# Attention stage of a one-core vision block: inputs split three eighths of a unit ahead of mixing, scores one eighth sooner, features in the first six eighths and values in the last two

## The chip, the cores and the metric

The kernel runs on one core of one Trainium2 chip. The metric is the device time of one execution in microseconds (us). Engines are named as in the profile: PE is TensorE (matmuls and transposes), ACT is ScalarE, DVE is VectorE, POOL is GpSimd, and SP is the engine that here only issues DMAs (SPq in the rows).

## The reference, cut to what matters

Sixteen sequences of 512 tokens with 256 channels pass a token mixer, an attention block with linear attention, and a mixture of experts. Only the first two are touched. In the attention block, per head (16 heads of 64):

```python
h = einsum('bhid,oi,od->bho', x, weighted_sum, weight)      # mixing
q = phi((h @ wq).reshape(b, s, H, DH), proj)                # phi = elu(.@proj) + 1
k = phi((h @ wk).reshape(b, s, H, DH), proj)
v = (h @ wv).reshape(b, s, H, DH)
kv   = kv + k_t[..., :, None] * v_t[..., None, :]           # running sums, causal
out  = einsum(q_t, kv) / (einsum(q_t, ksum) + 1e-6)
x    = x + out @ wo
```

The kernel computes this in chunks of 128 tokens: inside a chunk as masked scores (k times q) times values, and the chunks before as q times the running sums. Every operand is a pair of 16-bit numbers, a high part and a low part, and a product takes three matmuls (high by high, low by high, high by low).

## The kernel before, in words

`attention_phase` works in units of 256 tokens, half a sequence; there are 32 units (`UNITS`). A unit holds two chunks, and its program is cut into eight slots (`unit`, `for s in range(8)`): slot s works on chunk c = 2h + s // 4 and head group g = s % 4. All engines run the same list of steps in the same order (`run`), each with its own code for a step, and meet by semaphores. So a step that stands earlier in the list stands earlier on every engine and on SP's queue of DMAs. Each engine is strictly in order.

In each slot of unit u stand, in this order: the early use of a big bank (below), `outputs` (chunk c, group g), `turn` (transposes an output of two slots earlier), the finish of the early use, `scores` of some quad of heads, `outputs_split`, the late use, `sums`, `keys`, `scores_split`, `sums_split`, then the steps for inputs, and the finish of the late use.

- The big banks pF0 and pF1 are used in turn by thirteen uses per unit, listed slot by slot in `DENSE`: eight feature groups f0 to f7 and four value groups v0 to v3 of unit u+1, and the projection p0 of unit u-1. The first entry of a slot is the early use, the second the late one. A use waits until the use two before it has been read.
- A feature group is 12 matmuls, then on ACT a relu and an exponential (L768, L772), on DVE a sum and a cast to the high part `hi` (L869, L874), on POOL the low part `lo` (L965), and then SP moves both to where the scores read them (`phi` in the SP block). `FEAT_ORDER` makes the even groups f0, f2, f4, f6 queries, which take 8 DMAs of 64 KB (L507, L508, L516, L517, into qdh and qdl), and the odd groups keys, which take 4 (L510, L519, into ks). `hi` has four buffers and `lo` two, so the low part of group n waits until the DMAs of group n-2 have landed.
- `scores(i, c, q)` computes quad q of chunk c on PE (L628), DVE masks it into `sm`, ACT makes `sh`, and POOL (even q, L971) or DVE (odd q, L902) makes `sl`. For an even chunk, quad 0 waits for the DMAs of f0 to f3 of its unit and quad 2 for those of f4 to f7 (`all_moved`). `outputs` of group g = 0 needs quads 0 and 1, of g = 2 quads 2 and 3. Before, a slot computes the quad that lies two slots ahead.
- `split(far, k)` makes the 16-bit pair of piece k of the inputs of unit u+3: ACT makes xh, POOL xl (L959), and SP then loads the next unit's piece into the same place (`load`, L483; it waits for xh and xl). `mixed(far, k)`, the 12 matmuls L543 to L545 into pM, stands in slots 4 to 7. Before, piece 0 is split in slot 3 and piece k+1 right behind `mix` k.
- Norm statistics of unit u+2 stand in slots 0 to 2 (`mean`, `centre`, `var`, `rstd`, `x0`, `normed`), and the residual of unit u-1 behind p0 in slot 2 (POOL L991, two stores on SP, L491 and L493).

In the last units no unit lies ahead, so first the inputs and then the features drop out. The stages behind attention (from about 1575 us on) are not touched.

Of the kernel before, what the change touches and what calls it, by code (L numbers as in the profile page):

```python
# [28 lines left out]
XS = XK // 2  # L29
# [6 lines left out]
FEAT_ORDER = (0, 4, 1, 5, 2, 6, 3, 7)  # L36


DENSE = ((("f", 0),), (("f", 1), ("f", 2)), (("p", 0), ("f", 3)), (("v", 0), ("v", 1)), (("f", 4),),
         (("f", 5), ("f", 6)), (("f", 7), ("v", 2)), (("v", 3),))  # L40
LAST_BANK = 1
TURNS = 6 * CH - 2
AHEAD = 4
# [21 lines left out]
def after(u, n):  # L65

    return u[0] + (u[1] + n) // 2, (u[1] + n) % 2
# [27 lines left out]
def attention_phase(nc, io, w1_w, w2_w, mlp_loaded):  # L95
# [4 lines left out]
    with ExitStack() as ctx:  # L100
# [223 lines left out]
        def run(engine, steps):  # L324


            def step(name, *args):
                if name in steps:
                    steps[name](*args)

            def use(u, what, bank, before):


                kind, n = what
                if kind == "p":
                    step("project", after(u, -1), bank, before)
                elif kind == "f":
                    step("features", after(u, 1), n, bank, before)
                else:
                    step("values", after(u, 1), n, bank, before)  # L340

            def finish(u, what, bank):
                if what[0] == "f":
                    step("phi", after(u, 1), what[1], bank)
                elif what[0] == "p":
                    step("project_read", after(u, -1), bank)
                    step("residual", after(u, -1))

            def real(u):
                return u[0] < SEQS  # L350

            def mixed(u, k):
                step("mix", u, k)
                if k < XS - 1:
                    step("split", u, k + 1)
                else:
                    step("h", u)

            def normed(u):
                step("mean", u)  # L360
                step("centre", u)
                step("var", u)
                step("rstd", u)
                step("x0", u)
                step("normed", u)

            def dense(turn, first, last):


                slots, n = [], turn % 2  # L370
                before = {n: ("v", VALS - 2, 1), 1 - n: ("v", VALS - 1, 1)}
                for s in range(8):
                    uses = [], []
                    for place, (kind, k) in enumerate(DENSE[s]):
                        if not ((kind == "p" and first) or (kind != "p" and last)):
                            uses[place].append(((kind, k), n % 2, before[n % 2]))
                            before[n % 2] = (kind, k, 0)
                        n += 1
                    slots.append(uses)
                return slots  # L380

            def unit(u, start=False, last=False):


                i, h = u
                slots = dense(h, start, last)
                ahead, far = after(u, 2), after(u, 3)
                for s in range(8):
                    c, g = 2 * h + s // 4, s % 4
                    early, late = slots[s]  # L390

                    summed = (c, g - 2) if g >= 2 and c < CH - 1 else (c - 1, g + 2) if g < 2 and c > 0 else None

                    if g < 2:
                        quad = (i, c, g + 2)
                    elif c < CH - 1:
                        quad = (i, c + 1, g - 2)
                    else:
                        quad = None if last else (i + 1, 0, g - 2)
                    if s == 2 and real(ahead):  # L400
                        step("x0", ahead)
                        step("normed", ahead)
                    for what in early:
                        use(u, *what)
                    step("outputs", i, c, g)

                    if g >= 2:
                        step("turn", i, c, g - 2)
                    elif c > 0:
                        step("turn", i, c - 1, g + 2)  # L410
                    elif not start:
                        step("turn", i - 1, CH - 1, g + 2)
                    for what in early:
                        finish(u, *what[:2])
                    if quad is not None:
                        step("scores", *quad)
                    step("outputs_split", i, c, g)
                    if s == 1 and real(ahead):
                        step("var", ahead)
                        step("rstd", ahead)  # L420
                    for what in late:
                        use(u, *what)
                    if summed is not None:
                        step("sums", i, *summed)
                    if g in (1, 2) and c < CH - 1:
                        step("keys", i, c, g - 1)
                    if quad is not None:
                        step("scores_split", *quad)
                    if summed is not None:
                        step("sums_split", i, *summed)  # L430
                    if s == 0 and real(ahead):
                        step("mean", ahead)
                        step("centre", ahead)
                    if s == 3 and real(far):
                        step("split", far, 0)
                    if s >= 4 and real(far):
                        mixed(far, s - 4)
                    for what in late:
                        finish(u, *what[:2])

            step("split", (0, 0), 0)
            for k in range(XS):
                mixed((0, 0), k)
            normed((0, 0))
            step("split", (0, 1), 0)
            slots = dense(-1, True, False)
            for s in range(8):
                for what, bank_no, before in slots[s][0] + slots[s][1]:
                    use((0, -1), what, bank_no, before)
                    finish((0, -1), what, bank_no)  # L450
                if s < XS:
                    mixed((0, 1), s)
                elif s == 4:
                    normed((0, 1))
            step("split", (1, 0), 0)
            for k in range(XS):
                mixed((1, 0), k)
            for q in range(2):
                step("scores", 0, 0, q)
                step("scores_split", 0, 0, q)  # L460
            unit((0, 0), start=True)
            unit((0, 1))
            for i in range(1, SEQS - 1):
                unit((i, 0))
                unit((i, 1))
            unit((SEQS - 1, 0))
            unit((SEQS - 1, 1), last=True)
            step("turn", SEQS - 1, CH - 1, 2)
            step("turn", SEQS - 1, CH - 1, 3)
            step("project", (SEQS - 1, 1), LAST_BANK, ("p", 0, 1))  # L470
            step("project_read", (SEQS - 1, 1), LAST_BANK)
            step("residual", (SEQS - 1, 1))
# [4 lines left out]
        def _(sp):  # L477
# [53 lines left out]
            for k in range(XS):  # L531
                load((0, 0), k)
            run(sp, dict(split=split, phi=phi, residual=residual))
            sp.wait_ge(x1_stored, 16 * UNITS)
            sp.wait_ge(hx_stored, 16 * UNITS)
# [4 lines left out]
        def _(pe):  # L540
# [147 lines left out]
            def turn(i, c, g):  # L688
# [6 lines left out]
                for part, src in enumerate((oh, ol)):  # L695
                    for f in range(2):
                        w = 2 * part + f
                        mm = pe.transpose(pT[:, w * P:(w + 1) * P], src[:, n % 2, f * P:(f + 1) * P], ident[:, :])  # L698
                mm.then_inc(turned, 1)

            run(pe, dict(mix=mix, mean=mean, var=var, features=features, values=values, scores=scores, keys=keys,
                         outputs=outputs, sums=sums, turn=turn, project=project))

        @block.scalar
        def _(act):
# [109 lines left out]
            def sums_split(i, c, g):  # L815
# [5 lines left out]
                                     ACT.Copy).then_inc(kvh_ready, 1)  # L821

            run(act, dict(outputs=outputs, split=split, h=h, centre=centre, rstd=rstd, normed=normed, features=features, values=values,
                          scores_split=scores_split, turn=turn, outputs_split=outputs_split,
                          sums_split=sums_split))
# [1365 lines left out]
```

## Time and profile before

| what | us |
|---|---|
| median of 3 runs | 2545.34 (2538.14 to 2553.37) |
| the profiled execution's own time | 2542.18 |
| its span, first to last instruction | 2540.4 |
| PE / DVE / ACT / POOL busy | 2215.7 / 1784.6 / 1524.6 / 1467.8 |
| mean granted TensorE clock | 0.964 of full speed |

The profiled execution lies 3.2 us under the median. A matmul's row shows its latency (0.27 us for 256 columns), while a stream of them starts one every 0.11 us, so durations of PE are taken between the starts of rows. SP does not count as busy in the table of the page, but its DMA issues have rows of their own in the view by time.

### The profile page before, as it was taken

Reading aid. Unit: us, or ns where it says so; the run is one execution under the profiler, and the core shown is the slowest. Engines: PE = TensorE matmul, PEld = TensorE weight load, DVE = VectorE, ACT = ScalarE, POOL = GpSimd, SP = SyncE. Lnnn points to the kernel's source line nnn. Section 1 sums busy time; section 2 is a strip of 40 time slices with the busy share of each in tenths; the row PEclk is TensorE's granted clock in tenths of the full one; section 3 lists DMA queues with packets and bytes.
Section 4 is the critical chain, followed back from the end, with each engine's and each line's share of the span. In section 5 each row is a group of like instructions: output and inputs, shape, how many; then the busy total and the mean of one; then the engine's idle time right before and its main releaser. Section 6 shows DMA issues by size and latency. Waiting matters only on the chain. (4 is left out here: it accounts for less than half of the span.)

```text
span 2540.4 us, 64867 instructions
## 1 busy us (share of the span) xinstructions
PE 2215.7 (87%) x24112; PEld 1732.1 (68%) x24112; DVE 1784.6 (70%) x3983; ACT 1524.6 (60%) x2890; POOL 1467.8 (58%) x1449
## 2 busy tenths in 40 slices
PE   3799999999989899999999986799999999994764
PEld 2577777778778777777778775466666666662653
DVE  3477777777777777777777775478788887874443
ACT  3476676676766676667667664556566565651322
POOL 1466666575666666656657654035646555556676
PEclk8899999999999999999999998899999999997897
DMA  3344444344454343434433333111212111100775
GB/s 112 97 119 113 122 123 124 104 131 122 105 132 124 100 105 102 108 99 105 110 101 104 89 87 112 40 60 45 82 43 83 45 60 52 40 22 22 166 139 72
DMA packets 323208, 236.43 MB, mean 93 GB/s; under 512 B 40345, under 2 KB 288141, under 8 KB 322896
## 3 DMA queue, kind: packets, MB, share of 16 engines
q1 hardware_dynamic: 286640, 197.30, 28.6%
q0 software_dynamic: 23808, 21.74, 4.9%
q10 hardware_dynamic: 12448, 13.24, 1.6%
q8 instruction: 195, 3.19, 0.5%
q14 instruction: 117, 0.96, 0.1%
HBM read 73.32 MB, written 82.58 MB: 61 GB/s over the span
## 5 line engine op out<-in xcount | busy, mean ns | idle before, releaser
L965 POOL TENSOR_TENSOR lo<-z,hi 128x512 f16<-128x512 f32 x256 | 306.1, 1196 | 342.8 <-DVE hi L874 328.5
L1850 POOL DMA_INDIRECT slot_dram<-xt,slot_u x256 | 267.0, 1043 | 77.4 <-issue 77.4
L543 PE MATMUL pF<-nh,qk_h 128*128 128x256 f16 x1024 | 282.7, 276 | 7.5 <-DVE nl L862 4.4
L545 PE MATMUL pF<-nl,qk_h 128*128 128x256 f16 x1024 | 282.6, 276 | 0.0
L544 PE MATMUL pF<-nh,qk_l 128*128 128x256 f16 x1024 | 282.6, 276 | 0.0
L789 ACT ACTIVATE sh<-sm 128x512 f16<-128x512 f32 x256 | 159.5, 623 | 106.3 <-DVE sm L895 106.2
L984 POOL TENSOR_TENSOR kvl<-kvacc,kvh 128x260 f16<-128x260 f32 x192 | 157.4, 820 | 77.2 <-ACT kvh L820 77.1
L869 DVE SCALAR_TENSOR_TENSOR z<-pF,z 128x512 f32<-128x512 f32 x256 | 174.9, 683 | 24.6 <-ACT z L772 22.2
L768 ACT ACTIVATE z<-pF 128x512 f32<-128x512 f32 x256 | 150.4, 587 | 69.6 <-PE pF L545 69.6
L543 PE MATMUL pM<-xh,tok_h 128*128 128x256 f16 x512 | 141.3, 276 | 53.9 <-POOL xl L959 53.3
L895 DVE TENSOR_TENSOR sm<-pS,mask 128x512 f32<-128x512 f32 x256 | 174.5, 681 | 17.2 <-PE pS L629 16.9
L977 POOL TENSOR_TENSOR ol<-on,oh 128x256 f16<-128x256 f32 x256 | 171.9, 672 | 24.4 <-ACT oh L812 24.4
L874 DVE CAST hi<-z 128x512 f16<-128x512 f32 x256 | 174.7, 682 | 8.8
L543 PE MATMUL pO<-vh,sh 128*128 128x65 f16 x1024 | 120.5, 194 | 57.1 <-issue 48.2
L796 ACT ACTIVATE ot<-pT 128x512 f16<-128x512 f16 x256 | 149.3, 583 | 33.1 <-PE pT L698 32.9
L628 PE MATMUL pS<-qdh,ks 128*128 128x128 f16 x1024 | 143.6, 221 | 29.1 <-DMA ks<-lo 28.2
L772 ACT ACTIVATE z<-z 128x512 f32<-128x512 f32 x256 | 161.4, 630 | 8.1
L812 ACT ACTIVATE oh<-on 128x256 f16<-128x256 f32 x256 | 105.5, 412 | 96.9 <-DVE on L927 94.0
L1838 POOL TENSOR_TENSOR xt<-xn,xt 128x512 f16<-128x512 f32 x32 | 40.0, 1269 | 208.5 <-ACT xt L1521 208.5
L2100 POOL DMA_INDIRECT out_rows<-yb,xg x80 | 126.7, 1583 | 58.3 <-ACT yb L2045 33.0
L919 DVE TENSOR_SCALAR dn<-pO 128x4 f32<-128x4 f32 x256 | 39.9, 156 | 170.0 <-PE pO L545 169.7
L959 POOL TENSOR_TENSOR xl<-w_w,xh 128x512 f16<-128x512 f32 x128 | 147.9, 1158 | 18.1 <-ACT xh L719 18.1
(298 smaller groups left out, 8494.2 us busy)
## 6 DMA issues: line engine op xcount, KB each, us to landing
w_w<-in_x SPq DMA_DIRECT2D x128, 256.0 KB, 3.0
qdh<-hi SPq DMA_DIRECT2D x512, 64.0 KB, 2.1
qdl<-lo SPq DMA_DIRECT2D x512, 64.0 KB, 2.1
ks<-hi SPq DMA_DIRECT2D x256, 64.0 KB, 2.1
ks<-lo SPq DMA_DIRECT2D x256, 64.0 KB, 2.1
slot_dram<-blank ACTq DMA_DIRECT2D x8, 1360.0 KB, 7.1
xg<-slot_dram SPq DMA_DIRECT2D x40, 272.0 KB, 3.2
x_dram<-x SPq DMA_DIRECT2D x32, 256.0 KB, 2.4
```

The costliest lines, as they stand in the source:

```text
L543: pe.matmul(out, wh, mh, start=first, stop=False, skip_group_check=True)
L544: pe.matmul(out, wl, mh, start=False, stop=False, skip_group_check=True)
L545: return pe.matmul(out, wh, ml, start=False, stop=last, skip_group_check=True)
L772: nc.scalar.activation(z[:, s, :, :], z[:, s, :, :], ACT.Exp, scale=-1.0, bias=-math.log(PHI_DOWN)).then_inc(e_ready, 1)
L789: nc.scalar.activation(sh[:, q, :, :], sm[:, n % 2, :, :], ACT.Copy).then_inc(sh_ready, 1)
L869: nc.vector.scalar_tensor_tensor(z[:, s, :, :], pF[bank_no][:, :].rearrange("p (b n) -> p b n", b=2), 0.0, z[:, s, :, :], ALU.max, ALU.add ...
L874: nc.vector.tensor_copy(hi[:, n % MOVES, :, :], z[:, s, :, :]).then_inc(fh_ready, 1)
L895: nc.vector.tensor_tensor(sm[:, n % 2, :, :], pS[:, :].rearrange("p (a b) -> p a b", b=P), mask[:, :].unsqueeze(1).broadcast_to([P, 4, P]) ...
L965: nc.gpsimd.tensor_tensor(lo[:, n % 2, :, :], z[:, units(w, FEATS, n) % ZS, :, :], hi[:, n % MOVES, :, :], ALU.subtract).then_inc(fl_ready, 1)
L977: nc.gpsimd.tensor_tensor(ol[:, n % 2, :], on[:, n % 2, :, :].rearrange("p a b -> p (a b)"), oh[:, n % 2, :], ALU.subtract).then_inc(ol_re ...
L984: nc.gpsimd.tensor_tensor(kvl[:, heads, :], kvacc[:, heads, :], kvh[:, heads, :], ALU.subtract).then_inc(kvl_ready, 1)
L1850: nc.gpsimd.indirect_dma_start(io["slot_dram"], bass.IndirectOffsetOnAxis(slot_u[:, i % XT, c, k:k + 1], 0), xt[:, i % XT, c, :], None, bo ...
```

## The change

Four things change, and no instruction's size does.

1. `DENSE`: the uses of the big banks are dealt to the slots anew. Before they were f0 | f1 f2 | p0 f3 | v0 v1 | f4 | f5 f6 | f7 v2 | v3; now f0 f1 | f2 | p0 | f3 f4 | f5 | f6 f7 | v0 v1 | v2 v3.
2. Scores: a slot computes the quad three slots ahead instead of two.
3. Splits: piece s-1 of unit u+3 is split in slot s, for slots 1 to 4, three slots before its `mix`.
4. The lead-in before the first unit follows: the four splits of a unit stand before its mixing, and three quads are computed instead of two.

```diff
-DENSE = ((("f", 0),), (("f", 1), ("f", 2)), (("p", 0), ("f", 3)), (("v", 0), ("v", 1)), (("f", 4),),
-         (("f", 5), ("f", 6)), (("f", 7), ("v", 2)), (("v", 3),))
+DENSE = ((("f", 0), ("f", 1)), (("f", 2),), (("p", 0),), (("f", 3), ("f", 4)), (("f", 5),),
+         (("f", 6), ("f", 7)), (("v", 0), ("v", 1)), (("v", 2), ("v", 3)))
...
             def mixed(u, k):
                 step("mix", u, k)
-                if k < XS - 1:
-                    step("split", u, k + 1)
-                else:
+                if k == XS - 1:
                     step("h", u)
...
-                    if g < 2:
-                        quad = (i, c, g + 2)
+                    if g == 0:
+                        quad = (i, c, 3)
                     elif c < CH - 1:
-                        quad = (i, c + 1, g - 2)
+                        quad = (i, c + 1, g - 1)
                     else:
-                        quad = None if last else (i + 1, 0, g - 2)
+                        quad = None if last else (i + 1, 0, g - 1)
...
-                    if s == 3 and real(far):
-                        step("split", far, 0)
+                    if 1 <= s <= XS and real(far):
+                        step("split", far, s - 1)
...
-            for q in range(2):
+            for q in range(3):
                 step("scores", 0, 0, q)
                 step("scores_split", 0, 0, q)
```

PE's queue, from the last feature group of a unit (f7) to the quad that needs it (the pS row that waits for moved0 to moved3). Before, f7 is early in slot 6 and the quad is in slot 0 of the next unit:

```order
L543 MATMUL pF<-nh,qk_h 128x256 [waits f_ready]
...
L628 MATMUL pS<-qdh,ks 128x128 [waits moved3,moved2,sm_ready,moved1,moved0]
...
L543 MATMUL pF<-wv_h,nh 128x512 [waits f_ready]
...
L543 MATMUL pM<-xh,tok_h 128x256 [waits xl_ready,xh_ready]
...
L543 MATMUL pF<-nh,qk_h 128x256 [waits vl_ready,nl_ready,nh_ready]
...
L698 MATMUL pT<-ident,oh 128x128 [waits ol_ready,oh_ready,turn_read]
...
L628 MATMUL pS<-qdh,ks 128x128 [waits moved3,moved2,sm_ready,moved1,moved0]
```

Now, with f7 late in slot 5 and the quad in slot 7:

```order
L543 MATMUL pF<-nh,qk_h 128x256 [waits f_ready]
...
L543 MATMUL pM<-xh,tok_h 128x256 [waits xl_ready,xh_ready]
...
L543 MATMUL pF<-wv_h,nh 128x512 [waits f_ready]
...
L628 MATMUL pS<-qdh,ks 128x128 [waits sm_ready]
...
L543 MATMUL pF<-wv_h,nh 128x512 [waits vl_ready]
...
L698 MATMUL pT<-ident,oh 128x128 [waits ol_ready,oh_ready,turn_read]
...
L628 MATMUL pS<-qdh,ks 128x128 [waits moved3,moved2,sm_ready,moved1,moved0]
```

The first quad that waits for moved DMAs (quad 0) has gone ahead of f7 and quad 2 has come nearer: slot 7's v3 and mixing and the next unit's f0 no longer lie before it.

SP's queue around the group f4, the first of the four groups that quad 2 needs. Before (the ks rows are f3, then a load, f4, a load, f5):

```order
L510 DMA ks<-hi 64x2x256 [waits fh_ready]
...
L519 DMA ks<-lo 64x2x256 [waits fl_ready]
...
L483 DMA w1_w<-in_x 128x512 [waits xl_ready,xh_ready]
L507 DMA qdh<-hi 64x2x256 [waits fh_ready]
...
L516 DMA qdl<-lo 64x2x256 [waits fl_ready]
...
L483 DMA w1_w<-in_x 128x512 [waits xl_ready,xh_ready]
L510 DMA ks<-hi 64x2x256 [waits fh_ready]
```

Now the stores of the residual and two loads stand around f3, and f5 follows f4 with nothing between:

```order
L491 DMA x0_dram<-x0 128x2x256 [waits x1_ready1]
L493 DMA h_dram<-hT 128x2x256 [waits hx_ready1]
L483 DMA w1_w<-in_x 128x512 [waits xl_ready,xh_ready]
L510 DMA ks<-hi 64x2x256 [waits fh_ready]
...
L483 DMA w1_w<-in_x 128x512 [waits xl_ready,xh_ready]
L507 DMA qdh<-hi 64x2x256 [waits fh_ready]
...
L516 DMA qdl<-lo 64x2x256 [waits fl_ready]
...
L510 DMA ks<-hi 64x2x256 [waits fh_ready]
```

One load still stands right ahead of f4's DMAs; behind f4 there is one load left up to f7, where there were two.

## Rows read from the trace of the kernel before

**Rows 1.** Busy time per stretch of the steady part: PE, PEld, DVE, ACT, POOL, clock, DMA.

```profile
400.00:1400.00 1000.00, 916.87 (x12145) 782.80 (x12144) 758.74 (x1564) 690.86 (x1406) 643.05 (x673) 1.00 0.43 111
```

**Rows 2.** Waits of PE in 400 to 1400 us: total, times, longest.

```profile
PE pO L543 <- issue: 33.4, 22, 1.8
PE pM L543 <- POOL xl L959: 25.0, 43, 1.9
PE pS L628 <- DMA ks<-lo: 18.6, 18, 2.6
```

**Rows 3.** PE by time: slot 4's wait, 22 units apart (start, length, engine, operation).

```profile
413.84 0.19 PE L543 MATMUL pO<-vh,sh 128*128 128x65 f16 x1 [1.64 <-issue]
...
1431.02 0.19 PE L543 MATMUL pO<-vh,sh 128*128 128x65 f16 x1 [1.63 <-issue]
```

**Rows 4.** PE by time, one unit from f4 (slot 4) to quad 2.

```profile
732.17 0.27 PE L543 MATMUL pF<-nh,qk_h 128*128 128x256 f16 x1
...
735.39 0.19 PE L543 MATMUL pO<-vh,sh 128*128 128x65 f16 x1 [1.39 <-issue]
...
737.05 0.27 PE L543 MATMUL pM<-xh,tok_h 128*128 128x256 f16 x1 [0.23 <-POOL xl L959]
...
738.36 0.27 PE L543 MATMUL pF<-nh,qk_h 128*128 128x256 f16 x1
...
741.07 0.27 PE L543 MATMUL pF<-nh,qk_h 128*128 128x256 f16 x1
...
744.15 0.27 PE L543 MATMUL pF<-nh,qk_h 128*128 128x256 f16 x1
...
749.46 0.38 PE L543 MATMUL pF<-wv_h,nh 128*128 128x512 f16 x1
...
751.71 0.22 PE L628 MATMUL pS<-qdh,ks 128*128 128x128 f16 x1
...
753.51 0.27 PE L543 MATMUL pM<-xh,tok_h 128*128 128x256 f16 x1 [1.19 <-POOL xl L959]
...
759.45 0.22 PE L628 MATMUL pS<-qdh,ks 128*128 128x128 f16 x1 [2.58 <-DMA ks<-lo]
```

**Rows 5.** DVE by time: the low part of quad 1, ahead of slot 4's outputs.

```profile
734.50 0.69 DVE L902 TENSOR_TENSOR sl<-sm,sh 128x512 f16<-128x512 f32 x1
```

**Rows 6.** SP by time: DMA issues of f4, load, f5, load, f6, f7.

```profile
737.91 0.59 SPq L507 DMA_DIRECT2D qdh<-hi  x1
...
747.64 0.54 SPq L483 DMA_DIRECT2D w_w<-in_x  x1
748.22 0.59 SPq L507 DMA_DIRECT2D qdh<-hi  x1
...
754.71 1.25 SPq L519 DMA_DIRECT2D ks<-lo  x2
```

**Rows 7.** PE by time: slots 5, 6 and 7 of a first half.

```profile
691.92 0.27 PE L543 MATMUL pF<-nh,qk_h 128*128 128x256 f16 x1
...
703.95 0.38 PE L543 MATMUL pF<-wv_h,nh 128*128 128x512 f16 x1
```

**Rows 8.** SP, then PE, by time: f7's last issues and quad 2 elsewhere.

```profile
662.91 1.25 SPq L519 DMA_DIRECT2D ks<-lo  x2
...
665.88 0.22 PE L628 MATMUL pS<-qdh,ks 128*128 128x128 f16 x1 [0.49 <-DMA ks<-lo]
```

**Rows 9.** PE by time behind another wait for DMAs.

```profile
852.87 0.22 PE L628 MATMUL pS<-qdh,ks 128*128 128x128 f16 x1 [2.37 <-DMA ks<-lo]
...
854.44 0.42 PE L543 MATMUL pF<-nh,qk_h 128*128 128x256 f16 x1
...
857.00 0.26 PE L543 MATMUL pO<-vh,sh 128*128 128x65 f16 x1
```

**Rows 10.** Busy time per stretch, columns of rows 1: behind that wait, and behind rows 4's.

```profile
854.00:858.00 4.00, 4.00 (x34) 2.96 (x33) 1.09 (x4) 1.98 (x4) 1.47 (x2) 0.57 0.42 101
760.00:764.00 4.00, 4.00 (x46) 3.55 (x45) 2.53 (x6) 2.86 (x6) 1.85 (x3) 1.00 0.41 100
```

More of the change, by code:

```diff
@@ L439, in unit @@
                         finish(u, *what[:2])
-            step("split", (0, 0), 0)
             for k in range(XS):
+                step("split", (0, 0), k)
                 mixed((0, 0), k)
             normed((0, 0))
-            step("split", (0, 1), 0)
+            for k in range(XS):
+                step("split", (0, 1), k)
             slots = dense(-1, True, False)
@@ L454, in run @@
                     normed((0, 1))
-            step("split", (1, 0), 0)
             for k in range(XS):
+                step("split", (1, 0), k)
                 mixed((1, 0), k)
-            for q in range(2):
+            for q in range(3):
                 step("scores", 0, 0, q)
```

## The prediction

> **What bounds the kernel now.** I read the busy times by stretch first. In the steady part of attention, 400 to 1400 us, PE is busy 916.9 of 1000 us, the next engine, DVE, 759, and the granted clock is full [rows 1]. So PE sets the pace, and what can be won there is its idle time, 83.1 us. Two rows of the same wait 22 units apart (1431.02 and 413.84) give 46.24 us per unit of 256 tokens [rows 3]; PE's own work is 91.7% of that, 42.4 us, and 3.8 us are waits.
>
> The view of waits says which [rows 2]. Over 21.6 units: 33.4 us before outputs in slot 4, 1.55 per unit; 25.0 before a mixing that waits for POOL's xl, 1.16 per unit; 18.6 before scores that wait for the DMAs of ks, 0.86 per unit. About 0.3 per unit is small change. The first is labelled "issue", but outputs of an even group wait for quads 0 and 1, and DVE's low part of quad 1 ends at 735.19, just ahead of the start at 735.39 [rows 4, 5]: scores two slots ahead are too late there.
>
> Third I read SP's queue by time. It is no engine of the busy table, yet from f4's first issue (737.91) to f7's last (754.71 plus 1.25, so 755.96) it issues one DMA behind the other, 18.05 us for f4, a load, f5, a load, f6, f7 [rows 6]. The 12 issues of f6 and f7, 748.22 to 755.96, are 0.645 us each. Quad 2 of the next unit starts on PE at 759.45, after 2.58 us of waiting for them [rows 4]. So there is a second chain, nearly as long as PE's own: f4 on PE, SP's 24 issues, landing, quad 2. From f4's first matmul at 732.17 to the scores it takes 27.3 us here, and only because PE loses 1.39, 0.23 and 1.19 us on the way is the wait at its end as short as it is.
>
> **What the change removes.** Scores one slot sooner give `sl` of quad 1 a whole slot, over 4 us, where 1.4 to 1.6 were missing: the 1.55 go. Splits three slots ahead of mixing: xl missed by 0.23 to 1.19 us [rows 4], so the 1.16 go too. Splits do the same number of instructions on ACT, POOL and SP, only in slots 1 to 4. PE's work stays at 42.4 per unit. If nothing else happened, this were 2.7 us per unit.
>
> **What it moves against itself.** Quad 2 goes from slot 0 of the next unit to slot 7, while f4 goes only from early in slot 4 to late in slot 3. All the DMAs of f4 to f7 must now fit between those. PE's way, free of waits, in pieces [rows 4]:
> - f4 and the sums behind it: from f6 (741.07) to slot 6 (744.15) are 3.08 for features, sums and mixing; less 1.3 for a mixing (12 matmuls) and a small gap, 1.7.
> - slot 4: 738.36 less 732.17, less the waits 1.39 and 0.23: 4.57.
> - slot 5: 744.15 less 738.36: 5.79. Slot 6: 749.46 less 744.15: 5.31; it now has v0 and v1 for f7 and v2, and six matmuls of 512 columns are as long as twelve of 256.
> - slot 7 up to the scores: 751.71 less 749.46: 2.25.
>
> That is 19.6. In the other kind of unit slots 5 and 6 also hold keys and sums, 12.03 in place of 11.10 [rows 7], so 20.5; the mean is 20.1.
>
> SP's way, from f4's first matmul:
> - until SP issues f4. Nearest row: f6, today a late use behind an early one with POOL's xl and a load between, as f4 will be. Its first matmul is at 741.07 and its first issue at 748.22: 7.15 [rows 4, 6]. Today's f4, an early use with nothing before it on SP, takes 5.74 (732.17 to 737.91); that is the lower bound, since f3's four issues and a load now stand in front of it. Upper bound: POOL has the residual, xl, f3's low part and quad 2's `sl` in its queue just there, so one more of its 1.2 us items: 8.4. I take 7.15, the row of the same pattern.
> - 24 issues at 0.645: 15.5.
> - the one load left within it: 747.64 to 748.22, 0.6.
> - issues that get stretched: today 18.05 less 15.5 and two loads, 1.4; with one load half of it, 0.7 (0 to 1.4).
> - landing, from the last issue's end to the scores: 664.16 to 665.88 is 1.7 [rows 8], 755.96 to 759.45 is 3.5 [rows 4, 6]. Most waits are under 1 us, so the short one is the usual case: 2.0.
>
> Together 25.95 (23.5 to 29.4). Less 20.1 this leaves a wait of 5.9 us in every unit in slot 7 (3.5 to 9.3). The waits that vanish don't shorten it: PE just arrives sooner. Behind the waiting scores stand v3, mixing and all of the next unit, and no other engine has work to hand PE. SP's queue gets emptier in slots 6 and 7, which helps nobody.
>
> Smaller edits. `var` in slot 1 waits for ACT's square, which now has f1's relu and exponential and `sh` before it; PE has f2 and an outputs in between, so 0 to 0.5, within the 0.3 of small change. A value group in early place makes DVE wait for ACT in slots 6 and 7, as v0 and v3 do now: PE has a slot of room, nothing. POOL's low part of f6 must wait for f4's DMAs to land; what is behind it on POOL (`ol`, `sl`, `kvl` of slot 5) is needed in slot 7 or later, where PE waits anyway: nothing beyond the bound above. The lead-in waits for f7's DMAs a little sooner than it did: nothing.
>
> **The clock.** A long wait has a second price. Behind the wait of 2.37 us at 852.87 the granted clock is 0.57 over 854 to 858, which is mostly the lower level of 1.2 GHz, and the matmuls from 854.44 to 857.00 take 2.56 us [rows 9, 10]; the same twelve at 2.4 GHz take 1.3. Behind the 2.58 us at 759.45 the clock stays at 1.00 [rows 10]. So at 2.5 us it happens sometimes; at 5.9 us I expect it in nearly every unit. Price: 1.25 us for one feature group; some of the slow time falls inside the wait, some reaches further matmuls; I take 1.2 (0 to 3).
> The Trainium skill (TensorE: Matmul & The Clock Gate, Part 1: The HAM clock gate) says the array runs at half rate after an idle stretch and is released by sustained activity; by that rule each such wait is paid twice. The trace shows it at 852.87 and not at 759.45.
>
> **The sum.** Per unit 42.4 + 5.9 + 0.3 + 1.2 = 49.8, against 46.2 before: 3.6 us more. Some 30 of the 32 units have features of a next unit to wait for: 108 us. The last units have none, and sooner scores give back about 1.5 each there: 3 less. So 105 on the profiled execution's 2542.2, which stands 3.2 under the median of the runs shown: 2647; I say 2645.
>
> **The rivals.**
> - *The chain costs no more than the waits it replaces.* SP starts f4 at today's 5.7 us, since POOL is better spaced with xl out of slots 5 and 6, no issue is stretched, landing is 1.7: wait 3.5, too short to lower the clock much. 42.4 + 3.5 + 0.3 = 46.2: no change in the units, 3 us won at the end, 2539. For it: POOL's xl is gone from just before the mixings. Against: f3, a load and f4 now come within one slot. It decides where f4's start on SP comes under 6 us. Chance 0.12.
> - *The wait is there, but the clock holds*, as at 759.45. 48.6 per unit, 2.4 more, times 30, less 3: 2611. Chance 0.26.
> - *POOL becomes part of the chain.* f3 to f7 come in three slots with only two buffers for `lo`, so POOL stops for f4's landing and the stop reaches `kvl` and the start of f7; wait 8.0 and a lowered clock: 52, times 30: 2713. For it: POOL already waits for DVE and DMAs in turn. Against: SP is the slower of the two in that stretch. Chance 0.12.
> - Mine: 0.50.
>
> The main case alone gives 2615 to 2680 (wait 5.0 to 7.0). With the second case and part of the others the range is 2575 to 2700. A change within 0.5% (about 13 us) is what a measurement of this kernel can't tell from none. The first rival lies half there and half below: same 0.06, faster 0.06, slower 0.88.
>
> **What the profile after would show.** Right: "pS L628 <- DMA ks" grows from 18.6 us to over 100 in a stretch of 1000 us, once per unit in slot 7, 5 to 7 us each; the waits for xl and the "issue" before pO nearly vanish; SP issues without a gap from f4 to f7 and is idle afterwards; the clock of the steady part falls below 1.00, to about 0.95. PE's idle share rises from 8% to about 13%. Wrong: if pS waits stay under 3.5 us, or if SP starts f4 sooner than 6 us behind its first matmul; then the kernel is no slower. If f4 starts on time but low parts hold SP up (gaps in SP's row before L516 or L519), it is the third rival.

## The result

| | before | after |
|---|---|---|
| median, us | 2548.79 | 2712.43 (2702.66 upwards) |
| ratio to before, 95% interval | 1 | 1.064 (1.061 to 1.067) |
| profiled execution / its span | 2542.18 / 2540.4 | 2710.65 / 2708.9 |

One of the four runs of after took 3362.54 us at a mean granted clock of 0.638 and is left out of the ratio; the median of the other three is 2710.65. The kernel is slower, as forecast, but by 164 us and not by 100: the time lies 67 us above 2645 and outside the range. It is the third rival's number (2713), and whether it is also its mechanism is the question below.

First, where the time is. The first row of the stage behind attention is the same in both kernels; of before, then of after, PE by time (start, length, engine, line, operation):

```profile
1590.34 2.05 PE L1312 MATMUL pA<-x,ones 128*128 128x512 f32 x2 [15.91 <-PEq L1078]
```

```profile
1759.23 3.75 PE L1312 MATMUL pA<-x,ones 128*128 128x512 f32 x4 [16.24 <-PEq L1078]
```

It comes 168.9 us later, and the whole span is 168.5 us longer: all of the loss lies before this row, in attention. The steady part of after, busy time by stretch with the columns of [rows 1]; the stretches behind the first lie behind one wait:

```profile
400.00:1400.00 1000.00, 851.13 (x10718) 705.42 (x10715) 716.81 (x1382) 611.06 (x1246) 594.13 (x596) 0.93 0.38 100
779.00:783.00 4.00, 3.95 (x23) 2.30 (x24) 0.69 (x1) 0.34 (x1) 0.00 (x0) 0.50 0.00 0
783.00:787.00 4.00, 4.00 (x61) 3.64 (x59) 1.36 (x4) 2.78 (x6) 1.79 (x2) 0.97 0.00 0
800.00:804.00 4.00, 4.00 (x84) 3.75 (x81) 3.27 (x8) 2.29 (x5) 4.00 (x5) 1.00 0.37 89
```

PE is idle 14.9% of the time, where it was 8.3%, and the clock fell from 1.00 to 0.93. Behind the wait that ends at 779.05 it is 0.50, the level of 1.2 GHz, and in the next 4 us it is back at 0.97. At the low level the value group's matmuls of 512 columns start 0.43 us apart:

```profile
779.86 0.63 PE L543 MATMUL pF<-wv_h,nh 128*128 128x512 f16 x1
780.28 0.63 PE L544 MATMUL pF<-wv_h,nl 128*128 128x512 f16 x1
```

In kernel 6 below, at the full clock, those of a value group start 0.22 us apart:

```profile
767.78 0.38 PE L543 MATMUL pF<-wv_h,nh 128*128 128x512 f16 x1
768.00 0.38 PE L544 MATMUL pF<-wv_h,nl 128*128 128x512 f16 x1
```

The waits of PE in the same stretch (total, times, longest), which answer to [rows 2]:

```profile
PE pS L628 <- DMA ks<-lo: 110.7, 19, 6.5
PE pT L638 <- ACT ot L796: 15.9, 30, 0.8
PE pO L654 <- POOL kvl L984: 9.8, 9, 1.5
PE pM L572 <- ACT w_w L730: 7.2, 10, 0.7
```

The wait for xl and the "issue" before slot 4's outputs are gone, and once per unit PE waits 5.83 us for quad 2's DMAs. One unit of after, PE by time:

```profile
751.95 0.27 PE L543 MATMUL pF<-nh,qk_h 128*128 128x256 f16 x1
...
763.20 0.62 PE L638 MATMUL pT<-ident,ks 128*128 128x128 f16 x8 [0.81 <-ACT ot L796]
...
772.99 0.27 PE L698 MATMUL pT<-ident,oh 128*128 128x128 f16 x2
...
779.05 0.26 PE L628 MATMUL pS<-qdh,ks 128*128 128x128 f16 x1 [5.68 <-DMA ks<-lo]
```

And SP's queue in the same unit, answering to [rows 6]:

```profile
759.61 0.59 SPq L507 DMA_DIRECT2D qdh<-hi  x1
...
762.20 1.55 SPq L516 DMA_DIRECT2D qdl<-lo  x1
763.79 0.61 SPq L517 DMA_DIRECT2D qdl<-lo  x1
...
772.23 1.19 SPq L517 DMA_DIRECT2D qdl<-lo  x1
...
776.07 1.25 SPq L519 DMA_DIRECT2D ks<-lo  x2
```

f4's first matmul is at 751.95, SP issues from 759.61 to 777.32 without a gap, and the scores start at 779.05. SP then has nothing to issue until 788.52. In all 19 units of the steady part it is the same: SP issues from f4 to f7 without a gap, 17.4 us on average (16.6 to 18.1), and the scores start 1.7 us behind its last issue.

For these kernels I split the mean unit of the steady part in the same way: the distance between starts of p0 an even number of units apart (16 to 20), the waits of PE in it, and the rest, which is PE's work and whatever a lower clock adds to it. The last column but one is how much of the rest lay at the low level of the clock, by the trace's records of it. In us per unit:

| kernel | ratio to before | unit | waits | rest | at the low clock | main waits |
|---|---|---|---|---|---|---|
| before | 1 | 46.23 | 3.82 | 42.41 | 0.17 | outputs 1.52, xl 1.19, DMAs 0.90 |
| after | 1.064 | 52.02 | 7.65 | 44.38 | 3.97 | DMAs 5.83, keys 0.81, kvl 0.47, var 0.36 |
| splits alone | 0.9955 | 45.94 | 3.60 | 42.34 | 0.34 | outputs 1.84, DMAs 1.13, keys 0.61 |
| dealing alone | 0.9889 | 44.98 | 2.91 | 42.07 | 0.00 | xl 1.00, outputs 0.96, keys 0.91, DMAs 0.02 |
| scores alone | 1.1003 | 54.53 | 9.79 | 44.74 | 5.09 | DMAs 5.62, xl 1.66, var 1.57, keys 0.53 |
| dealing, splits | 1.0042 | 46.71 | 4.05 | 42.66 | 1.34 | outputs 2.41, keys 1.42 |
| scores, splits | 1.104 | 55.50 | 10.58 | 44.92 | 4.74 | DMAs 6.57, keys 1.76, var 1.57 |
| dealing, scores | 1.0677 | 51.45 | 7.08 | 44.37 | 4.37 | xl 3.37, DMAs 2.94, keys 0.40, var 0.36 |

"Dealing" is the new `DENSE`. In the table "outputs" is the wait before outputs for the low part of their scores (in slot 4, where it is labelled "issue"; in the two kernels with early splits and old scores 0.32 and 0.58 of it are in slots 6 and 0, labelled sl), "keys" a transpose of keys that waits for ACT's `ot`, "kvl" outputs that wait for POOL's low part of the running sums, "var" slot 1's variance matmuls.

The rest differs by little else than the clock. A stretch at half the rate does half the work, so half of the low time is lost; by this estimate the rest without it is 42.4 in after (44.38 less 1.98), 42.3 before and 42.0 to 42.6 in the others.

### The profile page after: what moved, and what is told of

It reads as the page before. It is cut to its first block and busy times, and to the rows that moved or that the text cites. A ratio compares the mean times of both kernels' runs of the same rounds, so it can differ in the third digit from the quotient of the medians.

```text
span 2708.9 us, 64867 instructions
## 1 busy us (share of the span) xinstructions
PE 2270.5 (84%) x24112; PEld 1746.4 (64%) x24112; DVE 1855.9 (69%) x3983; ACT 1522.1 (56%) x2890; POOL 1508.4 (56%) x1449
## 5 line engine op out<-in xcount | busy, mean ns | idle before, releaser
L971 POOL TENSOR_TENSOR sl<-sm,sh 128x512 f16<-128x512 f32 x128 | 159.3, 1244 | 264.5 <-ACT sh L789 264.2
L628 PE MATMUL pS<-qdh,ks 128*128 128x128 f16 x1024 | 153.1, 229 | 177.7 <-DMA ks<-lo 175.1
L778 ACT ACTIVATE vh<-pF 128x512 f16<-128x512 f32 x128 | 76.0, 594 | 278.8 <-PE pF L545 277.5
L977 POOL TENSOR_TENSOR ol<-on,oh 128x256 f16<-128x256 f32 x256 | 204.2, 798 | 35.5 <-ACT oh L812 35.5
L628 PEld LDWEIGHTS pS<-qdh,ks 128*128 128x128 f16 x1024 | 104.8, 103 | 183.7 <-issue 182.7
L902 DVE TENSOR_TENSOR sl<-sm,sh 128x512 f16<-128x512 f32 x128 | 132.2, 1033 | 44.6 <-ACT sh L789 44.6
L879 DVE SCALAR_TENSOR_TENSOR vl<-pF,vh 128x512 f16<-128x512 f32 x128 | 88.6, 692 | 107.2 <-ACT vh L778 105.2
```

Source lines behind the costliest of these rows:

```text
L628: pe.matmul(out, ks[:, h, toks], qdh[:, h, toks], start=k == 0, stop=False, skip_group_check=True)
L977: nc.gpsimd.tensor_tensor(ol[:, n % 2, :], on[:, n % 2, :, :].rearrange("p a b -> p (a b)"), oh[:, n % 2, :], ALU.subtract).then_inc(ol_re ...
```

## The experiments

**One part undone at a time.** Kernel 1 takes the changed kernel and gives it back the quads two slots ahead:

```diff
-                    if g == 0:
-                        quad = (i, c, 3)
+                    if g < 2:
+                        quad = (i, c, g + 2)
                     elif c < CH - 1:
-                        quad = (i, c + 1, g - 1)
+                        quad = (i, c + 1, g - 2)
```

> The changed kernel with the scores put back to two slots ahead; new dealing of features and values, early splits kept. Theory (the deadline of quad 2 is what costs): quad 2 is again in slot 0 of the next unit, about 5.1 us of PE work later than in slot 7, so the wait of 5.8 us for the DMAs of ks falls to about 0.8 per unit, the clock stays up, and the 1.5 us in slot 4 for DVE's low part come back: about 45.5 to 46.2 us per unit, 2520 to 2550 us. Rival (the crowding of f3 to f7 into three slots costs, by POOL's low parts that wait for DMAs): the waits stay, over 2640 us.

Measured: 2550.75, ratio 1.0042 (1.0023 to 1.0061). That is just above the expected range: the wait for DMAs fell to 0.01 and not to 0.8, but the outputs wait 2.41 and not 1.5, and keys 1.42. The loss is gone, and with it the long wait; of the low clock 1.34 us a unit are left, where after has 3.97. So the sooner scores are necessary for the loss. That it is quad 2 among them is what the waits say; this edit moves all quads. What remains in the kernel's waits:

```profile
PE pO L542 <- issue: 40.0, 22, 2.0
PE pT L637 <- ACT ot L795: 31.3, 29, 2.4
PE pO L542 <- DVE sl L901: 11.5, 11, 1.8
PE pS L627 <- DMA ks<-lo: 0.3, 1, 0.3
```

Kernel 2 is the changed kernel with the old `DENSE`.

> The changed kernel with the old dealing of features and values (DENSE of before); scores three ahead and early splits kept. Theory (SP's chain from f4 against the deadline in slot 7): f4 starts early in slot 4, SP follows 5.7 us behind it, 24 issues, one load and landing make 24.5 us, PE has 18.4 us of work up to slot 7's scores: a wait of about 6 us, so about as slow as the changed kernel, 2680 to 2720 us. Rival (crowding of the new dealing costs): the old dealing has it spread, so 2500 to 2560 us.

Measured: 2805.87, 1.104 (1.102 to 1.107), 86 us above the upper end. The wait for DMAs was about the expected 6 (6.57), but `var` and keys wait 3.3 together, where before had 0.2, and the rest is 2.5 above before's. The new dealing does not cause the loss; it makes it smaller.

Kernel 3 is the changed kernel with the old splits (piece k+1 behind `mix` k).

> The changed kernel with the splits put back right ahead of each mixing; new dealing and scores three ahead kept. Theory: the waits for xl come back in slots 5 to 7, but they lie ahead of the scores that wait for DMAs and so are hidden in that wait; two loads more stand in SP's chain (1.2 us more): 2700 to 2750 us. Rival (the early splits load POOL and ACT in slots 1 to 4 and delay f4): it is faster than the changed kernel by 30 us or more.

Measured: 2713.27, 1.0677 (1.065 to 1.07), as expected. Its waits show why the place of the splits matters so little here:

```profile
PE pM L544 <- POOL xl L960: 66.9, 32, 3.3
PE pS L629 <- DMA ks<-lo: 57.2, 18, 4.2
```

xl holds PE for 3.37 us a unit, and PE then waits 2.94 for the DMAs: together 6.3, where after waits 5.83 once. All of this wait for xl lies between f4 and quad 2, and SP's chain runs on while PE waits for something else, so the end of the wait does not move. A stall removed ahead of such a deadline comes back as waiting at it.

**One part alone.** Kernel 4 has only the earlier splits, kernel 10 only the sooner scores, kernel 11 only the new dealing:

```diff
-                    if s == 3 and real(far):
-                        step("split", far, 0)
+                    if 1 <= s <= XS and real(far):
+                        step("split", far, s - 1)
```

> The kernel before with only the splits moved three slots ahead of their mixing. Theory: the 1.16 us per unit of waits for xl go, the two loads leave SP's chain between f4 and f7 (1.2 us less), so the wait of quad 2 stays at about 0.9: about 1.1 us less per unit, 2500 to 2520 us. Rival (PE arrives at quad 2 sooner and waits longer there): no change, 2535 to 2550 us.

Measured: 2530.22, 0.9955 (0.994 to 0.997): a small gain, 10 us short of the expected range. xl's 1.19 a unit went, but the outputs wait 0.32 more, keys 0.4 more and the DMAs 0.2 more.

> The kernel before with nothing but the scores three slots ahead (old dealing, old splits). Theory: this part alone carries the loss. Quad 2 stands in slot 7 and f7 early in slot 6; the waits for xl come back but lie before the waiting quad, as they did with the splits put back: within 30 us of the 2806 of the same kernel with early splits. Rival (the early splits make the keys and var wait and are part of the loss): 2740 or less.

Measured: 2795.29, 1.1003 (1.099 to 1.102), as expected. This one edit, alone, loses more than the whole change:

```profile
PE pS L629 <- DMA ks<-lo: 101.3, 18, 6.2
PE pM L544 <- POOL xl L960: 31.6, 19, 1.7
```

> The kernel before with nothing but the new dealing of features and values. Theory: with quad 2 in slot 0 the dealing hardly touches the wait for DMAs; against the 2551 of new dealing with early splits, 1.2 us per unit of waits for xl return and some of the 1.4 for ACT's ot go: 2555 to 2590 us. Rival (the dealing gains by itself): under 2535.

Measured: 2511.93, 0.9889 (0.988 to 0.990): a gain that I had not expected. In its waits pS's is gone (18.6 before) and slot 4's is two thirds of 33.4:

```profile
PE pM L543 <- POOL xl L959: 22.0, 41, 1.2
PE pT L638 <- ACT ot L796: 21.4, 23, 1.5
PE pO L543 <- issue: 21.2, 22, 1.1
PE pS L628 <- DMA ks<-lo: 0.5, 1, 0.5
```

f4 starts half a slot sooner and quad 2 stays in slot 0 of the next unit, so SP's chain is out of the way. The expectation had the wrong sign here; its rival came true.

With these, all eight combinations are measured. The scores' edit costs 10.0% on the kernel before, 10.9% on top of the splits, 8.0% on top of the dealing and 6.0% on top of both. The dealing gains 1.1% alone and 3.0 to 3.6% with the sooner scores, but loses 0.9% on top of the early splits alone. The splits gain 0.45% alone and cost 1.5% on the new dealing; once the long wait is there they change the time by 0.3 to 0.4% either way, which the intervals hardly tell from nothing.

**Shortening SP's chain.** Kernel 5 is the changed kernel in which ACT issues f7's four DMAs at the end of slot 6, and SP does not:

```diff
+                    if s == 6 and not last:
+                        step("move_last", after(u, 1))
...
+                if n == FEATS - 1:
+                    return
```

> The changed kernel with the four DMAs of f7 issued from ACT (at the end of slot 6) instead of from SP, nothing else. Theory (quad 2 waits for the end of SP's run of issues): the run ends with f6, 2.6 us sooner, so the wait falls from 5.8 to about 3.2 us per unit and with it some of the lowered clock: 3.0 to 3.5 us per unit less, 2600 to 2630 us. Rival (the DMAs themselves, or POOL's low parts, are late, not their issue): within 15 us of 2712.

Measured: 2643.62, 1.036 (1.032 to 1.04), 14 us above the expected range. Four issues are 2.6 us of SP's time, and the wait went from 5.83 to 3.56, near the 3.2 that this predicts; the unit is 2.14 shorter, 69 us in all. The wait's length is SP's issuing. But the rest stayed at 44.33, and 3.94 us a unit of it are still at the low clock: waits of 3.6 us cost as much in the clock here as waits of 5.8.

```profile
PE pS L633 <- DMA qdl<-lo: 52.6, 15, 4.7
PE pS L633 <- DMA ks<-lo: 17.4, 7, 3.6
```

**Holding the clock.** Kernel 6 is the changed kernel with 80 small matmuls into unused columns ahead of the waiting scores; they add work and nothing reads them:

```diff
+                if c % 2 == 0 and q == 2:
+                    for _ in range(80):
+                        pe.matmul(pKV[:, 4 * VW:4 * VW + P], ident[:, :], ident[:, :], start=True, stop=True, skip_group_check=True)
```

> The changed kernel with 80 more matmuls of 128 columns, on constants and into an unused part of a PSUM bank, ahead of the scores that wait in slot 7; about 4.5 us of PE work inside a wait of 5.8. Theory (the wait is paid a second time through the clock, 44.2 less 42.4 = 1.8 us per unit): granted clock back to 1.00 in the steady part, 1.5 to 1.8 us per unit less, 2655 to 2670 us. Rival (the clock costs nothing because SP's chain sets the pace): the clock rises, the time stays at 2712 or goes up.

Measured: 2692.84, 1.0585 (1.056 to 1.061): 20 us won by the medians (14 by the ratios), where 42 to 57 were expected.

```profile
400.00:1400.00 1000.00, 924.86 (x12482) 792.68 (x12478) 728.83 (x1404) 619.74 (x1264) 601.80 (x604) 0.99 0.39 101
PE pS L631 <- DMA ks<-lo: 40.0, 21, 3.4
```

The clock is back at 0.99. The rest is 47.33 with the added matmuls, which take 4.47 of it, so PE's real work falls from 44.38 to 42.9 a unit: about 1.5 was the clock and is shown as such. Another 0.89 us a unit are still at the low level here, worth 0.44 by the estimate above, and with it the whole of the 2.0 is accounted for.

The gain is smaller than that, a unit of 51.10 in place of 52.02. To see why, I cut the unit in two, at f4's first matmul and at the start of quad 2's scores (means of the 19 units that start in 400 to 1400 us):

| us per unit | forecast | after | kernel 6 |
|---|---|---|---|
| f4's first matmul to SP's first issue | 7.15 | 7.69 | 7.71 |
| SP's issues of f4 to f7 | 16.8 | 17.38 | 17.79 |
| last issue's end to the scores | 2.0 | 1.72 | 1.76 |
| f4 to quad 2 by SP's chain | 25.95 | 26.79 | 27.26 |
| the same way on PE, without the wait and the added matmuls | 20.1 | 21.0 | 20.9 |
| quad 2 to the next unit's f4, on PE | 23.85 | 25.27 | 23.83 |
| unit | 49.8 | 52.06 | 51.09 |

All of the low clock in PE's work lies in the last part, and there the held clock gives back 1.44. PE's way ahead of the scores does not change. What takes back 0.47 is SP's chain, whose issues took 0.41 longer in this kernel; why, no run shows.

**Giving quad 2 its old distance.** Kernel 7 takes kernel 4 and computes quads 0 and 1 sooner but quad 2 in slot 0:

```diff
+                    quad = ((i, c, 2), (i, c, 3), (*ahead_c, 1) if more else None, None)[g]
+                    extra = (*ahead_c, 0) if g == 1 and more else None
```

> The kernel before with early splits, and with quads 0 and 1 of the next chunk computed one slot sooner (quad 0 at the end of the slot of group 1, quad 1 in the slot of group 2, none in that of group 3) while quads 2 and 3 stay where they were. Theory: the wait in slot 4 (1.9 us per unit with both of its rows) goes, but PE reaches quad 2 sooner and waits for SP there, 2.5 to 3 us in place of 1.2: little gained, 2500 to 2530 us against 2530 of the early splits alone. Rival (gain adds up): 2475 us or less.

Measured: 2638.84, 1.0371 (1.035 to 1.039), a clear miss. Kernel 8 adds ACT's issuing of f7's DMAs in slot 7.

> The same as the kernel with quads 0 and 1 sooner, and f7's four DMAs issued from ACT in slot 7. Theory: SP's run is 2.6 us shorter, so quad 2 waits for almost nothing; 42.4 us per unit and 1 us of small waits: 2450 to 2475 us. Rival (ACT's own work is held up by 2.6 us of issues and by the wait for the low part): no faster than the kernel with the quads alone.

Measured: 2705.27, 1.0631 (1.061 to 1.065), a larger miss. Kernel 7's waits:

```profile
PE pT L638 <- ACT ot L796: 56.2, 30, 2.7
PE pS L628 <- DMA qdl<-lo: 27.0, 13, 3.0
PE pS L628 <- DVE sm L895: 16.0, 7, 2.9
```

and one of those waits, first on PE, then on DVE:

```profile
743.94 0.22 PE L628 MATMUL pS<-qdh,ks 128*128 128x128 f16 x1 [1.43 <-DMA qdl<-lo]
```

```profile
743.12 0.68 DVE L895 TENSOR_TENSOR sm<-pS,mask 128x512 f32<-128x512 f32 x1
```

The label names a DMA, but DVE's `sm` ends at 743.80, just ahead of the start at 743.94. Of the 22 waits of pS in 400 to 1400 us, 20 start within 0.25 us of the end of an `sm`. Two quads in one slot share the one pS bank, so the second waits until DVE has read the first. I had left that out; the idea was not a fair trial of the distance. It is also not the whole miss: the longest waits here are those of keys for ACT's `ot`, 2.8 a unit where kernel 4 has 0.6, and 3.65 us a unit of PE's work are at the low clock. What makes `ot` late no run shows.

In kernel 8 the waits for pS are 4.4 a unit, where kernel 7 has 2.2, and half of them are now of another kind:

```profile
PE pS L633 <- DMA ks<-lo: 41.5, 19, 3.3
```

These 19 are real waits for DMAs, 2.2 us in each unit, and kernel 7 had almost none (0.7 us in all). The same edit that gained 2.5% in kernel 5 adds a wait here. ACT issues f7's DMAs in its own order of work, in slot 7, and with quad 2 in slot 0 SP had them done in time; that ACT issues them too late for it is the likely reading, not tested by itself.

**Looking for a faster kernel.** Kernel 9 takes kernel 4 and moves DVE's low part of a value group (L879) behind the slot's other work; 12 does the same to kernel 11; 13 adds to kernel 12 the splits in slots 2 to 5; 14 has those splits in the changed kernel:

```diff
-            def values(w, n, bank_no, before):
+            def values_low(w, n, bank_no):
...
-                    if 1 <= s <= XS and real(far):
-                        step("split", far, s - 1)
+                    if 2 <= s < 2 + XS and real(far):
+                        step("split", far, s - 2)
```

> The kernel before with early splits, and DVE's low part of a value group moved behind the outputs of its slot (early use) or to the end of the slot (late use). Theory: DVE no longer stands before the outputs waiting for ACT's high part, so the low part of quad 1 comes 0.5 to 1 us sooner and the 1.8 us in slot 4 shrink by as much; the wait for DMAs takes up to half of it back: 2505 to 2522 us against 2530. Rival (all of it comes back as waiting for the DMAs): 2530.

Measured: 2514.22, 0.9907 (0.989 to 0.993), as expected: 0.5% on kernel 4. Slot 4's wait fell from 1.52 to 0.30 a unit; 0.51 came back as a value group waiting for DVE's `vl`.

> The kernel before with the new dealing and with DVE's low parts of value groups moved behind the outputs; scores two ahead, old splits. Theory: with the new dealing the wait for DMAs is gone (0.02 us per unit), so what the later low parts win in slot 4 (1.0 us per unit there) is not given back: 44.0 to 44.4 us per unit, 2485 to 2500 us. Rival (ACT's share makes the slot-4 wait, not DVE's order): 2512.

Measured: 2510.93, 0.988 (0.986 to 0.990). A miss, and its rival came true. Against kernel 11's 2511.93 the edit gives nothing, and slot 4's wait stays at 0.95: in the new dealing no value group stands in slot 3, just ahead of it.

> The same with the splits two slots ahead of their mixing (slots 2 to 5) in place of the old places. Theory: the early splits of the change cost through ACT and POOL in slots 1 and 2, where the keys wait for ACT's ot; from slot 2 on one of the two places stays loaded: the 1.0 us of waits for xl go, 0.3 to 0.6 for ot come: 2475 to 2495 us. Rival (any split away from the mixing costs with this dealing): over 2510.

Measured: 2530.5, 0.9956 (0.994 to 0.997), a miss. xl's wait of 1.03 went, and that of the outputs grew from 0.95 to 2.39 a unit (1.94 in slot 4).

> The changed kernel with the splits two slots ahead instead of three. Theory: in the changed kernel small waits (ACT's ot, kvl, var) vanish or not without moving the time much, since the chain of f4 to quad 2 sets it; xl of slot 3 still lies in front of f4: 2700 to 2720 us. Rival (the early splits hold f4 up through slot 1's and 2's work on POOL and ACT): under 2690.

Measured: 2711.81, 1.0664 (1.065 to 1.068), as expected. In the changed kernel the place of the splits is hidden by the wait.

The best kernels here are the new dealing alone, 2512, and with later low parts, 2511: 1.1 to 1.2% faster than before and 7% faster than after.

## Why the forecast had the sign and missed the size

**What bounds the kernel.** PE's pace with SP's chain close behind it: right. Kernels 5 and 10 show it, one by taking issues from the chain, one by bringing its end nearer.

**The removals.** The 1.55 before slot 4's outputs and the 1.16 for xl went as said.

**The wait for DMAs: 5.83 measured, 5.9 forecast.** Both of its sides were longer than forecast, by the table beside kernel 6. SP's chain is 26.79 and not 25.95: its first issue comes 7.69 behind f4's first matmul (7.15 forecast), the issuing takes 17.38 (16.8; in the unit shown 17.7, with two stretched rows, L516 of 1.55 and L517 of 1.19, where 0.61 is usual), the landing 1.72 (2.0). PE's way is 21.0 and not 20.1, and the 0.9 between them are small waits that the forecast had put at nothing, such as the keys' wait at 763.20. That the difference of the two came out right is in part luck.

**The step that failed first: "0.3 of small change".** It measured 1.82. Keys wait for `ot` 0.81, kvl 0.47, `var` 0.36, transposes of keys for DVE 0.17. About half, 0.88, lies ahead of quad 2 and would have been waiting for SP's DMAs in any case; it is SP's longer chain that makes the unit longer there. The other 0.95, behind quad 2, costs its full length. I had argued that work behind f4's and f6's DMAs on POOL is needed only "where PE waits anyway". POOL does stop for the two buffers of `lo`, far more than before (2.6 us in 3 waits then, in the same stretch of after):

```profile
POOL lo L965 <- DMA qdl<-lo: 90.0, 38, 3.7
```

and `kvl` is late for PE nine times. That is the third rival's mechanism, but not its price: the wait was 5.8 and not 8.0, SP's queue has no gap before f7's low part in any unit, and the kernel reached 2712 by other terms. No run changes the number of buffers for `lo`, so how much of the 1.82 POOL's stop causes stays open. `var` had been priced at 0 to 0.5 and is within that here (0.36), but it is 1.57 in both kernels with the sooner scores and the old dealing, and absent from all four with the old scores: the likely reason is that the third quad's `sh` now stands ahead of ACT's square. That order was read in the queue; no run tests it alone.

**The second mis-sized term: the clock, 1.2 forecast.** 3.97 us a unit of PE's work lie at the low level, all behind quad 2, which is 1.98 lost by the estimate above; kernel 6 shows 1.5 of it directly. I took the price from twelve matmuls behind a shorter wait [rows 9, 10], and the low stretch reaches further.

**The sum with what was measured.** In the forecast's own terms, work, wait, small waits and clock: 42.4 + 5.83 + 1.82 + 1.98 = 52.0, where 49.8 was forecast. By where it costs: SP's chain 0.84, small waits behind quad 2 0.65 and the clock 0.78. That is 2.2 to 2.3 more a unit, and times 30 it is 67 us, the miss. The number of units and the place of the loss were right. The range failed because I had priced the small waits by today's, without a bound, and the clock's upper end (3) did not enter it together with them.

**The chances.** The first two rivals are refuted: the wait was not under 3.5, and the clock did not hold. Kernel 6 is the second rival made by force, and gave 2693, not 2611: the held clock gave back 1.44 us a unit, but SP's chain (27.3, where that rival's sum has 25.95) and the small waits are in it too.

**Open.** Why early splits add 1.4 us to the outputs' waits with the new dealing (kernels 1 and 13). In kernel 1 DVE's `sl` (L901) at 790.71 takes 1.19 us while POOL runs `ol` (from 790.67) and `kvl` (from 791.29), and it is on the way of a later output; that this makes the waits is argued, not shown.

## What to carry to other kernels

Draw the queue that issues DMAs as an engine of its own, with one duration per issue, and give every consumer of its last transfer a deadline; moving the consumer sooner is paid in full as soon as the two chains are equal, and stalls removed ahead of it win nothing. A wait of several us on TensorE is paid again in the clock (2 us of a unit of 52 here), and what it costs stands behind the wait. Keeping the array busy through it gave back 1.4 of that, and lost a third again to a longer chain of issues. Where an edit is a bundle, run each part alone: here one part carried the whole loss, and another was a gain.

## What the runs showed of the hardware

- Issuing a DMA of 64 KB costs SP 0.645 us, one behind the other, in both kernels. 24 issues are a chain of 15.5 us (17.4 in after, with stretched ones and a load), as long as a third of a unit, though the 16 DMA engines are busy only 0.38 to 0.43 of the time.
- The same DVE subtraction, 128x512 in f32 to f16, differs with its neighbours. DVE's `sl` in 400 to 1400 us of after, grouped by line (busy, mean ns, idle before):

```profile
L902 DVE TENSOR_TENSOR sl<-sm,sh 128x512 f16<-128x512 f32 x77 | 80.0, 1039 | 26.7 <-ACT sh L789 26.7
```

Before it took 783 ns on average, in the kernels of one or two parts 797 (splits), 845 (dealing) and 935 (dealing and splits). No instruction of it changed, only what POOL does beside it. In before it takes 0.69 us where POOL is busy for less than a fifth of its time (41 of 86) and 1.05 where POOL is busy for over four fifths (22); in after POOL is never so idle beside it.
- The clock was 0.50 in 779 to 783, behind a wait of 5.68 us, and 0.97 in the 4 us after. With waits of 3.6 us a unit (kernel 5) 3.94 us a unit of PE's work were at the low level, with 5.8 us 3.97.
